# Local attention layers: score masks, token shift, norm floor, gate table and projection loads done elsewhere

## The edit

- The mask is copied into the score bank by ScalarE, after Exp and before Square, and the two mask matmuls of each step go. Two matmuls per kernel stay, once ahead of the passes.
- The token shift for the feed-forward part is made by three transfers per pass, from `X` to `x_shifted` in SBUF, and the shift matmuls go; the statistics and the scaling read `x_shifted`.
- The floor 1e-24 of the sums of squares is a maximum over pairs (a reduction) where it was an operation with a scalar.
- In step j = 2 ScalarE runs one Gelu on one column ahead of Square, so that the Gelu table is loaded there.
- The projections of a layer are loaded by ScalarE's queue, at the start of the layer before.
- Layer norms count their steps by one semaphore where there were three.

```diff
@@ local layers
+            x_shifted = sb(st, "b_x_shifted", [P, LT, D])
+            masks = sb(st, "b_masks", [P, LT, 2 * WIN])
+            ss_floor = sb(st, "b_ss_floor", [P, 2, 16, 2])
+            no_gate = sb(st, "b_no_gate", [P, 1])
...
@@ sync
+                    def shift_x(f, b):
+                        sp.wait_ge(x_added, f * SEQ + SEQ)
+                        half, at = D // 2, b * LT
+                        sp.dma_start(x_shifted[0:1, 1, half:D], X[P - 1:P, bass.ds(at, 1), half:D]
+                                     .rearrange("p a c -> p (a c)")).then_inc(shifted, 16)
+                        sp.dma_start(x_shifted[:, :, 0:half], X[:, bass.ds(at, LT), 0:half]).then_inc(shifted, 16)
+                        sp.dma_start(x_shifted[1:P, :, half:D], X[0:P - 1, bass.ds(at, LT), half:D]).then_inc(shifted, 16)
...
                         n = l * B + b
+                        if ffn:
+                            shift_x(n - 1, before(b))
                         if x_follows:
                             fetch_x(l, b + 2)
...
@@ tensor
                         for p in range(4):
+                            if p == 3 and keys:
+                                pe.wait_ge(masked, m + 1)
                             last = nc.tensor.transpose(bank_b[:, p * P:(p + 1) * P],
...
-                    def scores(s, m):
+                    def scores(s, m, behind):
                         t = s % 2
-                        pe.wait_ge(q_out, m)
-                        pe.wait_ge(k_out, m)
-                        for j in range(2):
-                            nc.tensor.matmul(bank[3 + j][:, 0:8 * WIN].rearrange("p (h j) -> p h j", h=4),
-                                             ident_bf[:, :], masks_bf[:, t:t + 1, :].broadcast_to((P, 4, 2 * WIN)),
-                                             start=True, stop=False, skip_group_check=True)
+                        if not behind:
+                            pe.wait_ge(q_out, m)
+                            pe.wait_ge(k_out, m)
+                            pe.wait_ge(masked, m)
...
-                    def shift_x(f, b):
-                        pe.wait_ge(x_added, f * SEQ + SEQ)
-                        pe.wait_ge(x_ffn, f + B)
-                        r3, half = ffn_rows, D // 2
-                        nc.tensor.matmul(r3[:, :, half:D], shift_in[:, :], X[:, bass.ds(b * LT, LT), half:D], ...)
-                        nc.tensor.matmul(r3[:, 1:2, half:D], shift_over[:, :], X[:, bass.ds(b * LT, 1), half:D], ...)
-                        nc.tensor.matmul(r3[:, :, 0:half], ident[:, :], X[:, bass.ds(b * LT, LT), 0:half],
-                                         start=False, stop=True, skip_group_check=True).then_inc(shifted, 1)
...
-                            if j == 0 and ffn:
-                                shift_x(f, before(b))
@@ scalar
+                    def load_projections(l):
+                        if l > 0:
+                            act.wait_ge(w_low, l * 6)
+                            act.wait_ge(gains, l * 6)
+                        act.dma_start(wqkv[:, :], wqkv_d[l]).then_inc(wa_ld, 16)
...
-                    def squares(m, before):
+                    def squares(m, before, gates_follow):
+                        if gates_follow:
+                            nc.scalar.activation(no_gate[:, :], ones[:, 0:1], ACT.Gelu)
                         act.wait_ge(qk_full, m)
...
+                    def mask(s):
+                        nc.scalar.copy(scored.rearrange("p a (h j) -> p a h j", h=4),
+                                       masks[:, s % 2, None, None, :].broadcast_to((P, 2, 4, 2 * WIN))
+                                       ).then_inc(masked, 1)
...
                             if ok(j + 1):
                                 exps(j + 1, m + 1)
+                            if ok(j + 2):
+                                mask(j + 2)
                             if ok(j + 4):
-                                squares(m + 4, before=ok(j + 3))
+                                squares(m + 4, ok(j + 3), j == 2 and ffn)
@@ vector
-                        nc.vector.tensor_scalar(ss[:, t, :], ss[:, t, :], 1e-24, None, ALU.max).then_inc(floor_done, 1)
+                        nc.vector.tensor_reduce(ss[:, t, :], ss_floor[:, t, :, :], AX.X, ALU.max).then_inc(floor_done, 1)
...
-                        dve.wait_ge(shifted, f + 1)
+                        dve.wait_ge(shifted, (f + 1) * 48)
                         nc.vector.memset(pause[:, :], 0.0)
                         for t in range(LT):
-                            nc.vector.bn_stats(st6[:, t, :], ffn_rows[:, t, :]).then_inc(st_done, 1)
+                            nc.vector.bn_stats(st6[:, t, :], x_shifted[:, t, :]).then_inc(st_done, 1)
```

More of the change, by code:

```diff
@@ L96, in shape_constants @@
     c["rot_sin"] = lay(sin * scale * f(8), sin * inv)
[L97 to L101, removed]
     e = np.zeros((NEXP, NPR, 2, EH), f)
@@ L871, in _, with layer_norm @@
                     sp.wait_ge(oa_st, 16 * B * 4 * 16)
-        def layer_norm(tag, residual=None, load=None, keep=None, store=None):
+        def layer_norm(tag, residual, load=None, keep=None, store=None):
             GT = 8
@@ L880, in layer_norm @@
                 rstd = sb(st, f"{tag}_rstd", [P, 2, GT])
-                stats_ok, mv_ok, var_ok, rstd_ok, normed = (
-                    sem(f"{tag}_{n}") for n in ("stats_ok", "mv_ok", "var_ok", "rstd_ok", "normed"))
-                added = sem(f"{tag}_added") if residual is not None else None
+                moments, var_ok, rstd_ok, normed = (
+                    sem(f"{tag}_{n}") for n in ("moments", "var_ok", "rstd_ok", "normed"))
+                STEPS = 2 * GT + 1
                 kept = sem(f"{tag}_kept") if keep is not None else None
@@ L905, in statistics @@
                             tiles = bass.ds(n * GT, GT)
[L906 to L910, removed]
+                            nc.vector.tensor_tensor(X[:, tiles, :], X[:, tiles, :], residual[:, tiles, :],
+                                                    ALU.add).then_inc(moments, 1)
+                            dve.wait_ge(moments, n * STEPS + 1)
+                            nc.vector.memset(pause[:, :], 0.0)
                             for j in range(GT):
                                 nc.vector.bn_stats(stats[:, u, j, :], X[:, bass.ds(n * GT + j, 1), :]
-                                                   .rearrange("p a c -> p (a c)")).then_inc(stats_ok, 1)
-                            dve.wait_ge(stats_ok, (n + 1) * GT)
+                                                   .rearrange("p a c -> p (a c)")).then_inc(moments, 1)
+                            dve.wait_ge(moments, n * STEPS + GT + 1)
                             nc.vector.memset(pause[:, :], 0.0)
                             for j in range(GT):
-                                nc.vector.bn_aggr(mv[:, u, j, :], stats[:, u, j, :]).then_inc(mv_ok, 1)
-                            dve.wait_ge(mv_ok, (n + 1) * GT)
+                                nc.vector.bn_aggr(mv[:, u, j, :], stats[:, u, j, :]).then_inc(moments, 1)
+                            dve.wait_ge(moments, (n + 1) * STEPS)
                             nc.vector.tensor_scalar(var[:, u, :], mv[:, u, :, 1], EPS, None, ALU.add).then_inc(var_ok, 1)
@@ L969, in build_program @@
             lng, lnb = sb(st, "b_lng", [P, 1]), sb(st, "b_lnb", [P, 1])
-            shift_in, shift_over = sb(st, "b_shift_in", [P, P]), sb(st, "b_shift_over", [P, P])
-            masks0 = sb(st, "b_masks0", [P, LT, 2 * WIN])
-            masks_bf = sb(st, "b_masks_bf", [P, LT, 2 * WIN], BF16)
+            x_shifted = sb(st, "b_x_shifted", [P, LT, D])
+            masks = sb(st, "b_masks", [P, LT, 2 * WIN])
             sq = sb(st, "b_sq", [P, 2 * 8 * BD])
+            ss_floor = sb(st, "b_ss_floor", [P, 2, 16, 2])
             ss = sb(st, "b_ss", [P, 2, 16])
@@ L1020, in build_program @@
             gel_done, hid_done = sem("b_gel_done"), sem("b_hid_done")
+            masked = sem("b_masked")
             wqkv_d, wo_d = T["L0_ffn_Wqkv"], T["L0_ffn_Wo"]
@@ L1051, in _ @@
                         sp.dma_start(t[:, :, :, :].rearrange("p t a d -> p (t a d)"), T[name]).then_inc(c_ld, 16)
[L1052 to L1056, removed]
+                    sp.dma_start(masks[:, 0, :], T["window_first"]).then_inc(c_ld, 16)
+                    sp.dma_start(masks[:, 1, :], T["window"]).then_inc(c_ld, 16)
+                    sp.wait_ge(c_ld, 64)
                 @block.gpsimd
@@ L1065, in _ @@
                     nc.gpsimd.memset(eps[:, :], EPS)
+                    nc.gpsimd.memset(ss_floor[:, :, :, 1], 1e-24)
                     nc.gpsimd.memset(zero[:, :], 0.0)
@@ L1071, in _ @@
                     nc.vector.memset(xT_parts[64:128, :, 0:1].bitcast(F32), 0.0)
-                    dve.wait_ge(c_ld, 96)
-                    nc.vector.tensor_copy(masks_bf[:, :, :], masks0[:, :, :])
+                    nc.vector.memset(x_shifted[0:1, 0, D // 2:D], 0.0)
```

(45 more changed lines are left out.)

## The computation

```python
def shift_tokens(t):                       # second half of the features comes from the token before
    a, s = jnp.split(t, 2, -1)
    s = jnp.pad(s, ((0, 0), (1, 0), (0, 0)))[:, :-1]
    return jnp.concatenate([a, s], -1)

def l2norm(t):
    return t / jnp.maximum(jnp.linalg.norm(t, axis=-1, keepdims=True), 1e-12)

# attn_layer: q, k, v = shift_tokens(x) @ Wqkv; q = l2norm(q) * qs, k = l2norm(k) * ksc; rotary; then
mask = (it < jb) | (it > jb + w) | (jb == -1)          # windows of 32 queries, 64 keys
sim = jnp.einsum('bhwie,bhwje->bhwij', bq, bk2) * QK_SCALE
attn = jax.nn.softmax(jnp.where(mask, -jnp.finfo(sim.dtype).max, sim), -1)

# ffn_layer: LayerNorm, W1, a * gelu(gate), W2
for i in range(6):                         # x is (16, 256, 128), 16 heads of 64
    x = attn_layer(shift_tokens(x), ...) + x
    x = ffn_layer(shift_tokens(x), ...) + x
```

## The kernel as it stood

| what | value |
|---|---|
| time, median of 3 runs | 5434.16 us (5433.43 to 5441.67) |
| time of the profiled execution | 5438.91 us |
| its span | 5437.1 us |
| busy in the span: PE, PEld, DVE, ACT, POOL | 5002.4, 4184.4, 3985.2, 3053.6, 3422.4 us |
| busy from 2000 to 3000 us: PE, DVE, ACT, POOL | 966.92, 823.94, 662.55, 912.39 us |
| PE clock granted from 2000 to 3000 us | 0.99 |
| POOL per step: L1205, L1209, L1214 (mean, 2500 to 2780 us) | 2360, 2910, 1904 ns |
| POOL per pass: L1220, L1221, L1223, L1225, L1231, L1234 | 194, 194, 694, 195, 613, 727 ns |
| ACT copy of q or of k, L1560, L1562 | 581, 605 ns |
| ACT Square L1570; table load | 1024; 1283 ns |
| DVE floor L1703 | 520 ns |

### One profiled run, no edit

How to read it: one execution, slowest core, us unless ns; L and a number is a source line. 1 busy time by engine, 2 the same in 40 slices (tenths; PEclk the granted TensorE clock), 3 DMA queues, 4 the chain that set the end, 5 groups by cost and what they waited for, 6 DMA issues and landing times. The chain is left out here.

```text
span 5437.1 us, 209937 instructions
## 1 busy us (share of the span) xinstructions
PE 5002.4 (92%) x86704; PEld 4184.4 (77%) x86704; DVE 3985.2 (73%) x7728; ACT 3053.6 (56%) x5637; POOL 3422.4 (63%) x2161
## 2 busy tenths in 40 slices
PE   6999999976999999999999999999999998588879
PEld 5888888865888888888888888888888887355557
DVE  4776777767788888888888888888888886554543
ACT  2333333324666666666666666666666665366654
POOL 1111111118899999998999999989999996221212
PEclk8999999988999999999999999999999999798889
DMA  1000000003222222222222322232222221000000
GB/s 43 6 6 6 6 6 6 6 19 84 64 62 62 70 77 62 62 69 75 63 63 64 80 61 62 67 78 62 62 65 69 63 63 43 4 0 0 0 5 16
DMA packets 364798, 241.51 MB, mean 44 GB/s; under 512 B 146656, under 2 KB 360446, under 8 KB 363535
## 3 DMA queue, kind: packets, MB, share of 16 engines
q1 hardware_dynamic: 361680, 232.82, 17.5%
q10 hardware_dynamic: 2752, 3.15, 0.2%
HBM read 25.21 MB, written 4.25 MB: 5 GB/s over the span
## 5 line engine op out<-in xcount | busy, mean ns | idle before, releaser
L1209 POOL TENSOR_TENSOR b_rnorm<-b_ss,neghalf 128x16 f32<-128x16 f32 x384 | 1117.8, 2911 | 77.0 <-DVE b_ss L1703 65.9
L1205 POOL TENSOR_TENSOR b_rot<-b_t 128x1024 f32<-128x1024 f32 x384 | 907.0, 2362 | 147.8 <-DVE b_t L1692 145.8
L1690 DVE TENSOR_TENSOR b_t<-psum,b_cosg 128x1024 f32<-128x1024 f32 x384 | 470.2, 1225 | 456.5 <-ACT b_sq L1570 453.4
L1214 POOL TENSOR_TENSOR b_qk<-b_rot,b_rnorm 128x1024 f32<-128x1024 f32 x384 | 731.0, 1904 | 57.8 <-POOL b_rnorm L1209 6.4
L1570 ACT ACTIVATE b_sq<-psum 128x1024 f32<-128x1024 f32 x384 | 393.3, 1024 | 515.6 <-PE psum L1325 515.5
L1320 PE MATMUL psum<-b_w_hi,b_xT_parts 128*128 128x512 f32 x1152 | 526.0, 457 | 30.3 <-issue 23.2
L384 POOL TENSOR_TENSOR a_k_diag<-a_k_parts,a_head_rows 128x1024 fp32r<-128x1024 f32 x64 | 119.9, 1894 | 656.3 <-PE psum L521 606.7
L1697 DVE TENSOR_REDUCE b_ss<-b_sq 128x16 f32<-128x1024 f32 x384 | 463.9, 1208 | 0.0
L1325 PE MATMUL psum<-b_w_hi,b_xT_parts 128*128 128x512 f32 x1152 | 461.2, 400 | 2.3 <-issue 2.3
L1321 PE MATMUL psum<-b_w_lo,b_xT_parts 128*128 128x512 f32 x1152 | 458.6, 398 | 2.8 <-issue 2.8
L1404 PE MATMUL psum<-b_wo,b_oT 128*128 128x128 f32 x3072 | 425.3, 281 | 0.8 <-ACT b_oT L1588 0.8
(11 more groups left out here) (251 smaller groups left out, 12341.9 us busy)
## 6 DMA issues: line engine op xcount, KB each, us to landing
b_v_win<-b_v SPq DMA_DIRECT2D x2304, 65.0 KB, 2.0
b_v_win<-b_v SPq DMA_DIRECT2D x1152, 32.5 KB, 1.9
oa<-XR SPq DMA_DIRECT2D x1024, 2.0 KB
xcur<-X SPq DMA_DIRECT2D x111, 128.0 KB, 2.0
b_wqkv<-in_L_ffn_Wqkv_dram SPq DMA_DIRECT2D x6, 1536.0 KB, 6.7
b_wo<-in_L_ffn_Wo_dram SPq DMA_DIRECT2D x12, 256.0 KB, 2.9
out_dram<-X SPq DMA_DIRECT2D x8, 256.0 KB, 2.3
b_w<-in_L_ffn_W_dram SPq DMA_DIRECT2D x6, 341.0 KB
```

The lines of the kernel that those rows point to most:

```text
L1205: nc.gpsimd.tensor_tensor(rot[:, i, :, :], t1[:, i, :, :], t2[:, i, :, :], ALU.add).then_inc(rot_done, 1)
L1209: nc.gpsimd.tensor_tensor(rnorm[:, i, :], ss[:, i, :], neghalf[:, :], ALU.pow).then_inc(rn_done, 1)
L1214: nc.gpsimd.tensor_tensor(qk[:, i, :, :], rot[:, i, :, :], rnorm[:, i, :, None].broadcast_to((P, 16, BD)), ALU.mult).then_inc(qk_done, 1)
L1690: nc.vector.tensor_tensor(t14, x4, tab(cosg, slice(0, BD), BD), ALU.mult)
```

## Expected

TensorE was taken to set the pace in the local layers, GpSimd to bound next. Per pass, 2.4 us saved less 1.2 lost gives 1.2, about 115 us over 96 passes, plus perhaps 10 from the floor: 5310 us, range 5235 to 5400.

## Timing with the edit

Run time went down by 1.5%.

The changed kernel took 5352.07 us, median of 4 runs (5346.9 to 5357.65), where the kernel before took 5433.8 us on the same chip (4 runs): a ratio of 0.9847, 95% interval 0.983 to 0.9865, or 82 us less. The profiled execution has a span of 5349.9 us, 87.2 less than the one before. From 2000 to 3000 us, inside the local layers, the granted clock was 0.99 of full speed in both kernels, so the clock is not the cause.

The account below looks back on a forecast made before the run.

Parts of the forecast that it names:

- The pass as a whole: Local layers: 2.4 us off TensorE's sequence less 1.2 lost in step j = 2 gains 1.2 us a pass.
- The shift: TensorE's token shift, once per pass: removing it saves 0.88 us, counting half of the idle 0.44 before it.
- Loads change nothing: Claim that layer norms and loads change nothing in the kernel's time.
- The mask: TensorE's mask matmuls, each step: removing them saves 0.38 us of 0.42, since the scores' first weight load needs a place.
- Step j = 2: Square starts about 1.8 us later, TensorE waits 1.3 for q, last gate about 0.8 later; net loss about 1.2.
- The one-column Gelu: ScalarE ahead of Square in step j = 2: estimated to take about 0.2 us.
- The floor by pairs: VectorE's floor, now 520 ns: perhaps 10 us gained in all by not holding VectorE up.
- GpSimd's bound: GpSimd's operations total 31.3 us of a pass of about 34; gains beyond some 2 us a pass, 190 in all, unlikely.

## Looking back

### Why the prediction was right: the relief of TensorE, and what it missed at the layer changes

The prediction said 5310 us, range 5235 to 5400, and faster. The measured 5352 us lies inside, 42 us above the forecast. In the repeating pass the forecast hit, by errors that cancelled. The 42 us are 36 us more at the layer changes and 10 us that the floor was to give and did not, less 4 us by which the pass did better.

**Main cause.** The kernel is faster because TensorE lost the mask and shift matmuls, and its own sequence sets the pace in three of the four steps of a pass. With both put back and everything else left changed, the kernel took 5432.26 us, a ratio of 0.9988 to the kernel before (0.9979 to 0.9998), where the changed kernel has 0.9847. The shift is the larger part: with it put back alone the kernel took 52 us more, with the masks put back alone 14 more. All the rest together is worth 0.12% (0.02 to 0.21). That is a net figure: in the changed kernel the early Gelu costs 19 us and the load by ScalarE gains some 15. The layer norms' part was not measured by itself.

**The pass as a whole: right.** A pass is one sequence of 256 tokens, in four steps j = 0 to 3, each counted from its first projection weight load to the next step's. Predicted 1.2 us saved per pass; measured 34.34 to 33.09, 1.25 us. The steps, measured against predicted: j = 0 -1.21 (-1.26), j = 1 -0.20 (-0.38), j = 2 +0.42 (+0.8), j = 3 -0.23 (-0.38). Steps 0, 1 and 3 gained 0.38 us less than forecast and step 2 lost 0.38 less: the exact hit on the pass is luck.

**The shift: right in its step, wrong in its price.** Predicted 0.88 us a pass; with the shift put back alone the step j = 0 took 9.04 us instead of 8.04, so 1.0, and a pass 0.92. But the prediction priced the transfers at nothing, since they had most of a step before the statistics needed them. They need all of it. In a steady pass they are issued 1.66 us after the rows are ready, and VectorE's statistics start some 7.0 us after the first issue, behind about 0.35 us of VectorE's time idle. So there is no margin, and whatever delays the transfers at a layer change delays VectorE. The third pass of the second layer in the changed kernel shows it: VectorE's last residual of the sequence, SyncE's queue, VectorE's statistics, TensorE's wait. (The bracket at the statistics says "issue" because the profile shows no releaser; by the program they wait for the three transfers.)

```profile
1885.31 0.28 DVE L1738 TENSOR_TENSOR X<-psum,X 128x128 f32<-128x128 f32 x1
```

```profile
1886.43 0.61 SPq L1117 DMA_DIRECT2D b_v_win<-b_v  x1
1887.08 0.59 SPq L1119 DMA_DIRECT2D b_v_win<-b_v  x1
1887.72 2.39 SPq L1121 DMA_DIRECT2D b_v_win<-b_v  x3
1891.05 0.59 SPq L1129 DMA_DIRECT2D b_x_shifted<-X  x1
1891.76 1.61 SPq L1131 DMA_DIRECT2D b_x_shifted<-X  x1
1893.52 0.79 SPq L1132 DMA_DIRECT2D b_x_shifted<-X  x1
```

```profile
1899.03 0.29 DVE L1756 BATCH_NORM_STATS2 b_st<-b_x_shifted 128x6 f32<-128x128 f32 x1 [5.37 <-issue]
```

```profile
1902.11 0.20 PEld L1432 LDWEIGHTS psum<-ident,b_xn 128*128 128x128 f32 x2 [3.17 <-ACT b_xn L1611]
```

The rows that the shift needs were ready at 1885.59; its transfers stood behind those of the windows until 1891.05, 5.5 us later, where a steady pass has 1.66. VectorE, which works in order, stood still for 5.37 us with the next rotation behind it, and TensorE for 3.17. This is not one pass alone: from the thirteenth pass on, VectorE's idle times ahead of the statistics exceed their median by 47.7 us in all (6.7 of them in the last two passes), where it is 1.8 in the kernel before and 2.0 with the shift alone put back on TensorE. The passes around the five layer changes exceed the median pass by 64.6 us in all, 28.7 before; with the shift alone put back it is 22.3. So the transfers cost 42 us there, the largest thing that the prediction missed.

**"Loads change nothing": wrong, in the change's favour.** With the load of the projections moved back to SyncE's queue the kernel took 5366.69 us, 15 more, ratio 0.9871 (0.9855 to 0.9887) against 0.9847 (0.983 to 0.9865). The intervals overlap, but the passes around the layer changes bear it out: they exceed the median pass by 79.3 us instead of 64.6. The reason is the shift: in that kernel the 1.5 MB load was issued on the same queue ahead of it, and in the third pass of the second layer VectorE waited 10.23 us where it now waits 5.37. Before the change there was no shift on the queue to hold up; what moving the load is worth without it was not measured.

**The mask: the term was too large.** Predicted were 0.38 us a step from a gap of 0.42 in the trace. With the masks put back, steps 0, 1 and 3 took 0.22, 0.15 and 0.22 us more and step 2, where ScalarE's copy is in the way, 0.37 less: some 0.2 to 0.26 us net a pass, and 14 us in all.

**Step j = 2: the mechanism was right, the size half.** The prediction said that the mask copy and the early table load would delay Square there and make TensorE wait for the copy of q. They do: Square starts 1.6 us later in its step, 1.8 forecast, and TensorE waits 1.14 us in the trace, 1.3 forecast. The one-column Gelu, put at about 0.2 with no row for it, takes 0.20. But the last gate comes 0.31 us later in its step, not 0.8. In the medians TensorE turns the outputs 1.12 us later (4.84 us into the step, 3.72 before), and from there to the last gate it needs 1.86 us where it needed 2.67. Of these 0.8 us the wait for Gelu is about 0.5 (52.3 us in 96 waits before). Another 0.2 is the mask matmuls, which stood between the two; the prediction's 0.8, which is 1.3 less 0.49, does not take them off. Without the early Gelu the kernel took 5333.01 us, 19 less: the outputs are turned at 3.72 us again, but the last gate comes only 0.22 us sooner. Taking the load out of the way of Gelu had put it in the way of q, and the one-column Gelu was pure cost. The Trainium skill, ScalarE: Activation LUTs, section "What ACT_TABLE_LOAD costs", gives about 1283 ns for a load; the trace agrees, 1283 ns mean over the 188 loads of the repeating passes. The page adds a drain of about 1380 ns to every switch to a different set. The runs show none: without the early Gelu the load began 0.02 us after the copy of v had ended and Gelu 0.02 us after the load (copy 2608.52 for 0.61, load 2609.15 for 1.28, Gelu 2610.45), so the measurement decides, and a switch costs little more than the load here.

**The floor by pairs: no gain, predicted 10 us.** VectorE's operation did fall, from 547 ns mean to 175, but with it put back the kernel took 5357.44 us, ratio 0.9853 (0.9836 to 0.9869), no difference beyond the interval. TensorE then waited 73.2 us for VectorE ahead of turning q and k instead of 20.8, and 37 us less for ScalarE right after, and no step of the pass changed by more than 0.01 us.

**GpSimd's bound: not reached.** It was busy 934 us of 1000 in the middle of the local layers, 912 before; no run here shows a pass held to its 31.3 us, the shortest being 32.8 without the early Gelu. By the prediction's own numbers, 34 less 31.3, the room was 2.7 us a pass, not the 2 that it names.

### What to carry to other kernels

Price work taken off the engine that sets the pace by how far its neighbours' starts move together, not by its own width: here 0.2 us for a mask whose gap was 0.42. Work moved onto a queue or a second engine must be priced in the worst passes too, not only the steady one; here the queue's fixed order made a small transfer wait 5.5 us for whatever was to be issued before it. Where an engine works without a gap between two of its deadlines, moving a piece from behind one to in front of the other may only move the wait: here it did, and the operation added for the move cost 19 us.

### What the runs showed of the hardware

An operation of VectorE with a scalar on 16 elements in SBUF had a duration that depended on GpSimd; the same maximum as a reduction did not. Duration in ns, minimum, median and maximum, with the floor put back and in the changed kernel:

```profile
L1721 DVE TENSOR_SCALAR b_ss<-b_ss x384: 162/350/2267, 1255.9 to 4481.3; 128x16 f32<-128x16 f32 x192
```

```profile
L1721 DVE TENSOR_REDUCE b_ss<-b_ss_floor x384: 174/175/186, 1257.7 to 4487.1; 128x16 f32<-128x32 f32 x192
```

In the kernel before, one such operation began at 2627.38 and ended 1.57 us later, at 2628.95, as GpSimd's addition (2626.55 for 2.37) ended at 2628.92. With the floor put back this holds without exception: 359 of the 384 operations began while GpSimd's addition of the rotated parts (L1209) ran, and each ended at least 0.028 us after it. In the changed kernel 361 reductions began under that addition too, and some ended as much as 2.05 us before it. The Trainium skill, GPSIMD Engine Reference, section "1. Specifications", lists contention on the SBUF interfaces that GpSimd shares with VectorE, for VectorE's instructions in a two-port mode or with two SBUF inputs. The rows fit that, but no row shows in which mode an operation ran. That this was worth nothing in time was the surprise.

From the end of the last issue of the shift's three transfers (64 KB or less, from SBUF to SBUF) to the statistics that waited for them it took 4.77 us in the median, and between 4.70 and 4.80 in 95 of 96 passes. The fetch of the next sequence, issued right behind them, shows the same on the pages (count, KB each, median us from issue to landing), before and after; with the shift put back on TensorE it is 2.1 again:

```profile
xcur<-X SPq DMA_DIRECT2D x111, 128.0 KB, 2.0
```

```profile
xcur<-X SPq DMA_DIRECT2D x111, 128.0 KB, 4.7
```
